# A decoder layer on eight cores: the projection and convolution of x in larger units, own tokens taken out of them, levels, seam and gate in two halves of channels

## The diff under test

The own tokens of xs are no longer projected by themselves: an xs unit is one channel tile for all 4 batches and all 256 tokens (1,024 columns in two PSUM banks; two units in turn), and its last 32 tokens a batch are the own ones. Only B and C keep own tiles. The first two units run in halves of two batches, the last, B, has 224 tokens a batch. Weights of two tiles are loaded ahead of the rest, and batch 0 is normalised before the statistics of batch 1. The own products with dt and D move from GpSimd to VectorE, where they read PSUM, and the copy of xs to SBUF goes. C.B of the past is computed as rows, copied, transposed and copied. Levels, seam, gate and own sums run in two halves of 256 channels.

```diff
-M_ORDER = (MB, *range(MZ), MC)
+M_ORDER = (0, 1, MB, MC, 2, 3)
-UNITS = [(m, pair) for pair in range(B // 2) for m in (MB, *range(MZ))]
-UNIT_BANKS = (6, 7, 2)
+UNITS = (*range(MZ), MB)
+UNIT_BANKS = (6, 4)
+CONVS = [(0, 0), (1, 0), (0, 1), (1, 1), (2, None), (3, None), (4, None)]
...
+            def fill_half(n, half):
+
+                pe.wait_ge(in_wx if n >= 2 else in_wx1, 16)
+                pe.wait_ge(hT_sb, 2 * half + 2)
+                if n >= 2:
+                    pe.wait_ge(unit_taps[HALO - 1], conv_done(n - 2, half))
+                for kd in range(KD):
+                    mm = pe.matmul(unit_psum(n)[:, batches(half), 0:tokens(n)], w_x[:, M_AT[UNITS[n]], kd, :],
+                                   hT[:, kd, batches(half), 0:tokens(n)], start=(kd == 0), stop=(kd == KD - 1))
+                mm.then_inc(unit_ps[half], 1)
...
+            def past_products():
+
+                pe.wait_ge(xc_ready, len(UNITS))
+                for b in range(B):
+                    mm = pe.matmul(PS[b * OWN:(b + 1) * OWN, CB_PAST_BANK, 0:PAST], bc_own[:, 1, b * OWN:(b + 1) * OWN],
+                                   xc[:, MB, b, 0:PAST], start=True, stop=True)
+                mm.then_inc(cb_rows_ps, 1)
...
             transpose_h(0)
+            keep_warm(WARM_START[1])
+            fill(0, 0)
             transpose_h(1)
...
+            fill(0, 1)
+            fill(1, 0)
             transpose_h(2)
             transpose_h(3)
-            pe.wait_ge(in_wx, 16)
-            past_channels(1)
+            fill(1, 1)
             step_sizes()
-            own_channels(0)
-            own_channels(1)
-            past_channels(2)
+            fill_half(0, 1)
+            fill_half(1, 1)
             own_step_sizes()
-            past_channels(3)
+            own_channels()
             exponents()
+            gate_values()
+            fill_half(2, 0)
+            fill_half(2, 1)
             past_weights()
...
+            own_by_token(0)
+            own_products()
+            fill_half(3, 0)
+            fill_half(3, 1)
+            past_by_token(0, 0)
+            past_by_token(0, 1)
+            fill_half(4, 0)
+            level(2, 0)
+            fill_half(4, 1)
+            past_by_token(1, 0)
+            own_by_token(1)
+            past_by_token(1, 1)
+            level(0, 0)
+            past_by_token(2, 0)
+            level(1, 0)
+            past_by_token(2, 1)
+            past_products()
+            past_by_token(3, 0)
+            past_products_turned()
+            level(2, 1)
+            past_by_token(3, 1)
+            seam(0)
+            level(0, 1)
+            level(1, 1)
+            seam(1)
...
+            own_silu(0)
+            act.wait_ge(z_ps, 1)
+            act.activation(z[:, :], PS[:, Z_BANK, :], ACT.Silu).then_inc(z_sb, 1)
+            first_tap(2, 0)
+            past_silu(0)
+            own_silu(1)
+            act.wait_ge(own_taps, 2 * HALO)
+            act.activation(bc_own[:, :, :], bc_own[:, :, :], ACT.Silu).then_inc(bc_own_ready, 1)
+            first_tap(2, 1)
...
+            first_tap(3, 1)
+            own_silu(2)
+            past_silu(2)
+            first_tap(4, 0)
+            own_silu(3)
+            first_tap(4, 1)
+            past_silu(3)
+            past_silu(4)
...
             token_stats(0)
+            normalised(0)
             token_stats(1)
-            normalised(0)
...
+            def unit_tap(i, tap):
+
+                n, half = CONVS[i]
+                mine = batches(half)
...
+                into = xc[:, UNITS[n], mine, tap:tokens(n)]
+                dve.scalar_tensor_tensor(into, unit_psum(n)[:, mine, 0:tokens(n) - tap], conv_w[:, UNITS[n], HALO - tap:TAPS - tap],
+                                         into, ALU.mult, ALU.add).then_inc(unit_taps[tap - 1], 1)
...
+            def own_steps(g):
+                dve.wait_ge(xs_own_ps, g + 1)
+                dve.wait_ge(dt_own_sb, 1)
+                dve.tensor_tensor(heads(half_hid(xsd[:, :], g)), heads(half_hid(PS[:, XS_BANK, :], g)),
+                                  over_head(half_heads(dt_own[:, 0, :], g)), ALU.mult).then_inc(xsd_ready, 1)
+
+            def own_base(g):
+                dve.wait_ge(coef_ready, 1)
+                dve.tensor_tensor(heads(half_hid(own_term[:, :], g)), heads(half_hid(PS[:, XS_BANK, :], g)),
+                                  over_head(half_heads(coef[:, :], g)), ALU.mult).then_inc(own_base_ready, 1)
...
+            unit_tap(4, 1)
+            own_steps(0)
+            unit_tap(4, 2)
+            unit_tap(4, 3)
...
+            unit_tap(5, 1)
+            own_base(0)
+            unit_tap(5, 2)
+            weigh_past(0, 0)
+            unit_tap(5, 3)
+            weigh_past(0, 1)
+            unit_tap(6, 1)
+            own_steps(1)
+            own_base(1)
+            unit_tap(6, 2)
+            last_level(0)
+            weigh_past(1, 0)
+            unit_tap(6, 3)
+            weigh_past(1, 1)
+            gated_level(0, 0)
+            weigh_past(2, 0)
+            gated_level(1, 0)
+            weigh_past(2, 1)
+            weigh_past(3, 0)
+            weigh_past(3, 1)
+            last_level(1)
+            gate(0)
+            add_own(0)
+            gated_level(0, 1)
+            gated_level(1, 1)
+            gate(1)
+            add_own(1)
```

More of the change, by code:

```diff
@@ L184, in decoder_layer @@
             "w_past_ready")
[L185 to L191, removed]
+        own_ps, own_tap3, own_taps, bc_own_ready, xc_own_ready, xc_ready = sems(
+            "own_ps own_tap3 own_taps bc_own_ready xc_own_ready xc_ready")
+        unit_ps, first_taps = [sem(f"unit_ps{half}") for half in range(2)], [sem(f"first_tap{half}") for half in range(2)]
+        unit_taps = [sem(f"unit_tap{tap}") for tap in range(1, TAPS)]
+        xs_own_ps, own_base_ready, cb_own_ps, cb_own_sb, cb_past_ps, cb_past_sb, cbm_ready, diag_ready, diag_sum = sems(
+            "xs_own_ps own_base_ready cb_own_ps cb_own_sb cb_past_ps cb_past_sb cbm_ready diag_ready diag_sum")
+        xsd_ready, src_ready, coef_ready, z_ps, z_sb, level_ps, term_ready, own_sum, y_own_ready, scale_ready = sems(
+            "xsd_ready src_ready coef_ready z_ps z_sb level_ps term_ready own_sum y_own_ready scale_ready")
         past_tok_ps, seam_ps, yz_seam_ready, yz_ready, sq_ready, ms_ready, rms_ready = sems(
@@ L204, in decoder_layer, with own_psum, tokens, batches @@
                 "dev_ready var_log gated og_ready o3_ps out_ready stored")
[L207 to L211, removed]
+        DT_BANK, Z_BANK, XS_BANK, CB_BANK, CB_PAST_BANK, O1_BANK = 2, 2, 2, 1, 7, 3
+        LEVEL_BANKS = ((4, 5, 3), (6, 2, 3))
+        SEAM_BANKS = (4, 5)
+        TOK_BANK = 0
+        YZT_BANKS = (0, 1)
         VAR_BANKS = (4, 6)
-        WARM_BANK = UNIT_BANKS[1]
+        WARM_BANK = UNIT_BANKS[0] + 1
+        HALF_HID = HID // 2
         OWN_TILE = B * (OWN + HALO)
-        def own_psum(m):
-            at = (m % 3) * OWN_TILE
-            return PS[:, 4 + m // 3, at:at + OWN_TILE].rearrange("p (b t) -> p b t", b=B)
+        def own_psum(i):
+            return PS[:, 0, i * OWN_TILE:(i + 1) * OWN_TILE].rearrange("p (b t) -> p b t", b=B)
+        def tokens(n):
+            return L if UNITS[n] != MB else PAST
         def unit_psum(n):
-            return PS[:, UNIT_BANKS[n % len(UNIT_BANKS)], 0:2 * PAST].rearrange("p (b t) -> p b t", b=2)
-        def past_units(n):
-            return sum(m != MB for m, _ in UNITS[:n])
+            bank = UNIT_BANKS[n % 2]
+            return PS[:, bank:bank + 2, :].rearrange("p a (b t) -> p (a b) t", b=2)
+        def batches(half):
+            return slice(0, B) if half is None else slice(2 * half, 2 * half + 2)
+        def conv_done(n, half):
+            return CONVS.index((n, half) if (n, half) in CONVS else (n, None)) + 1
+        def slot(b):
+            return b % 2 * (B // 2) + b // 2
+        def half_hid(ap, g):
+            return ap[..., g * HALF_HID:(g + 1) * HALF_HID]
         def heads(ap):
@@ L382, in exponents, with gate_values, own_by_token @@
                 mm.then_inc(ex_ps, 1)
+            def gate_values():
+                pe.wait_ge(in_z, 16)
+                pe.wait_ge(u_ready, 1)
+                pe.wait_ge(hT_own_ready, 1)
+                for kd in range(KD):
+                    mm = pe.matmul(PS[:, Z_BANK, :], hT_own[:, kd, :], w_z[:, kd, :], start=(kd == 0), stop=(kd == KD - 1))
+                mm.then_inc(z_ps, 1)
+            def own_by_token(g):
+                pe.wait_ge(xc_own_ready, 2 * g + 2)
+                if g == 0:
+                    pe.wait_ge(z_sb, 1)
+                else:
+                    pe.wait_ge(own_base_ready, 1)
+                for m in range(2 * g, 2 * g + 2):
+                    mm = pe.transpose(PS[:, XS_BANK, m * P:(m + 1) * P], xc_own[:, m, :], ident[:, :])
+                mm.then_inc(xs_own_ps, 1)
@@ new lines, in own_products @@
+            def own_products():
+                pe.wait_ge(bc_own_ready, 1)
```

(204 more changed lines are left out.)

300 lines of the change are left out of this document (93 added, 207 removed).

## The program it belongs to

```python
x = x + ssm(layernorm(x), ...)       # the change acts here
x = x + experts(layernorm(x), ...)
x = x + mix(layernorm(x), ...)

def ssm(x, ...):                     # x: 4 x 256 x 256, HID 512, 64 heads of 8, N 128
    zxbcdt = x @ W_in.T              # z 512, xBC 768, dt 64 channels
    xBC = silu(causal_conv4(xBC))    # xs 512, B 128, C 128 channels
    dt = softplus(dt_raw + dt_bias)
    # y[i] = sum over j <= i of (C_i . B_j) exp(cum_i - cum_j) dt_j xs_j
    y = y + D * xs
    yz = y * silu(z)
    return rmsnorm(yz) * norm_w @ W_out.T
```

## Baseline

| what | us |
|---|---|
| time, median of 2 runs (86.99 to 88.27) | 87.63 |
| the profiled execution's own time | 87.04 |
| its span, slowest core (8 cores: 84.1 to 85.3) | 85.3 |
| PE (TensorE) busy | 75.0 (88%) |
| DVE (VectorE) busy | 58.7 (69%) |
| POOL (GpSimd) busy | 39.1 (46%) |
| ACT (ScalarE) busy | 34.8 (41%) |
| taps of the units, DVE L926, 30 operations | 19.1 |
| own taps, DVE L917, 18 operations, in 14 to 56 us | 4.8 |
| last addition into yz begins | 53.33 |

### Its profile

One profiled execution on the slowest core, in us unless ns is written; L12 is line 12 of the kernel. 1 busy time (PEld: TensorE's weight loads), 2 busy tenths in 40 slices (PEclk: granted clock), 3 DMA queues, 4 the chain that ended last, 5 costly groups with the idle time before them and its releaser, 6 DMA issues.

```text
span 85.3 us, 1427 instructions; the slowest of 8 cores (84.1 to 85.3 us)
## 1 busy us (share of the span) xinstructions
PE 75.0 (88%) x510; PEld 54.9 (64%) x510; DVE 58.7 (69%) x161; ACT 34.8 (41%) x80; POOL 39.1 (46%) x63
## 2 busy tenths in 40 slices
PE   3941999999998979999999999995999969989870
PEld 3931798359456337675582545794998959987740
DVE  1238982679999999999989957253444445986540
ACT  6000615548579977872383500700020013372520
POOL 2033250788888724999999965022000020500400
PEclk9997556999999999999999999999999999999999
DMA  1989999999950000000000000000000000000001
GB/s 24 163 242 259 299 324 320 295 362 342 324 205 0 0 0 0 8 4 0 0 4 0 0 0 0 8 0 0 0 0 0 0 0 0 8 0 0 0 0 62
DMA packets 3319, 6.93 MB, mean 81 GB/s; under 512 B 496, under 2 KB 1520, under 8 KB 3184
## 3 DMA queue, kind: packets, MB, share of 16 engines
q1 hardware_dynamic: 3312, 6.84, 26.4%
HBM read 6.71 MB, written 0.13 MB: 80 GB/s over the span
## 4 chain that ended last, share of the span: by engine, by line
PE 55%; DVE 28%; DMA 5%; ACT 3%; issue 3%; POOL 1%; SPq 1%; DVEq 0%; ACTq 0%
PE PS L361 11%; DMA x_all<-in_packed 5%; DVE xc_own L917 5%; DVE xc L926 5%; PE PS L529 4%; PE PS L341 4%; PE PS L303 4%; PE PS L535 4%; PE PS L443 4%; PE PS L459 4%; PE PS L392 4%; PE PS L313 2%; PE PS L513 2%; PE PS L468 2%; DVE dta_from L958 2%
## 5 line engine op out<-in xcount | busy, mean ns | idle before, releaser
L926 DVE SCALAR_TENSOR_TENSOR xc<-PS,small,xc 128x446 f32<-128x446 f32 (+2 forms) x30 | 19.1, 673 | 2.7 <-ACT xc L590 2.4
L341 PE MATMUL PS<-before_own 128*128 128x128 f32 x102 | 14.7, 295 | 1.3 <-DVE before_own L873 1.3
L361 PE MATMUL PS<-hT,w_x 128*128 128x448 f32 x36 | 15.3, 547 | 0.4 <-DVE xc L926 0.4
L341 PEld LDWEIGHTS PS<-before_own 128*128 128x128 f32 x102 | 13.8, 210 | 1.7 <-DVE before_own L873 1.3
L361 PEld LDWEIGHTS PS<-hT,w_x 128*128 128x128 f32 x36 | 6.2, 190 | 5.2 <-issue 3.8
L590 ACT ACTIVATE xc<-PS,small 128x448 f32<-128x448 f32 x10 | 6.3, 626 | 5.0 <-PE PS L392 2.5
L628 ACT ACTIVATE xc<-xc 128x448 f32<-128x448 f32 x10 | 5.5, 575 | 6.0 <-DVE xc L926 6.0
L757 POOL TENSOR_TENSOR rs<-ve,mhalf 128x2 f32<-128x2 f32 x4 | 3.0, 743 | 7.9 <-DVE ve L884 7.9
L303 PE MATMUL PS<-ident_sb,x_all 128*128 128x128 f32 x16 | 3.7, 397 | 3.1 <-DVE x_all L889 3.1
L833 POOL TENSOR_TENSOR src<-xsd,ex_slot 128x512 f32<-128x512 f32 x6 | 6.2, 1078 | 0.0
L879 DVE BATCH_NORM_STATS2 st<-x_all 128x6 f32<-128x256 f32 x8 | 3.0, 416 | 3.9 <-DMA x_all<-in_packed 3.9
(11 more groups left out here) (167 smaller groups left out, 141.7 us busy)
## 6 DMA issues: line engine op xcount, KB each, us to landing
x_all<-in_packed SPq DMA_DIRECT2D x4, 256.0 KB, 5.0
experts_w<-in_packed SPq DMA_DIRECT2D x1, 1024.0 KB, 12.1
w_x<-in_packed SPq DMA_DIRECT2D x1, 640.0 KB, 7.4
w_z<-in_packed SPq DMA_DIRECT2D x1, 512.0 KB, 8.5
w_out_sb<-in_packed SPq DMA_DIRECT2D x1, 512.0 KB, 10.3
w_qk<-in_packed SPq DMA_DIRECT2D x1, 512.0 KB, 12.6
cb_m<-in_packed SPq DMA_DIRECT2D x1, 448.0 KB, 9.5
rows<-in_packed SPq DMA_DIRECT2D x1, 288.0 KB, 8.8
```

Of the source, the lines that this page charges most:

```text
L341: pe.matmul(PS[:, WARM_BANK, 0:P], before_own[:, :], before_own[:, :], start=True, stop=True)
L361: mm = pe.matmul(unit_psum(n), w_x[:, M_AT[m], kd, :], hT[:, kd, 2 * pair:2 * pair + 2, 0:PAST], start=(kd == 0), stop=(kd == KD - 1))
L926: dve.scalar_tensor_tensor(mine[:, :, tap:], unit_psum(n)[:, :, 0:PAST - tap], conv_w[:, m, HALO - tap:TAPS - tap], mine[:, :, tap:], ALU. ...
```

## Timing with the edit

The kernel now needs 3.5% more time.

The changed kernel took 90.04 us (median of 11 runs, 89.79 to 90.21), the kernel before 88.32 (10 runs, 86.5 to 92.87). The ratio is 1.0347, 95% interval 1.03 to 1.0394: slower by about 3%. The ratio leaves out slow runs, in which some cores show a lower clock and a longer span, and the four runs of the kernel before that it keeps lie between 86.5 and 87.64 us with a mean of 87.0, so the loss is about 3.0 us and not the 1.7 between the two medians. The profiled execution took 90.01 us, its slowest span is 88.2 us where it was 85.3.

What follows compares the result with a forecast made beforehand. VectorE's convolution was taken to set the pace, with TensorE nearly full too. Start -1.6, VectorE's sum +0.7 and end +0.1 us gave -0.8 us on the profiled 87.0: 86.2 us, range 84.3 to 88.6.

Steps and rivals of the forecast that it cites:

- TensorE works as long on levels and seam in halves: End of the kernel: halving costs TensorE no time, but B projected last and two copies before the seam add about 0.1 us.
- A change pays only if it shortens VectorE's sum or starts it earlier, without making gaps: Between 20 and 46 us: VectorE's convolution sets the pace, with VectorE busy 9.67 us and TensorE 9.57 in 30 to 40 us.
- The strongest way to the other side: ScalarE's queue holds a first tap behind a SiLU waiting for VectorE, about 1.2 us at three places: 89 us; slower 0.19.
- The start: Before VectorE's first tap: batch 0 normalised first and first weights split off start the projection earlier, about -1.6 us.
- VectorE's sum: VectorE's convolution taps and added work: -2.3 us from larger taps, +3.0 from moved products, split levels and following taps; net +0.7 us.
- taps that follow their own predecessor: VectorE's convolution: each such tap pays about 0.09 us, some 1 us in all, within the +3.0 us.

## Review

### Why the prediction was wrong

The prediction was 86.2 us, a gain of 0.8; the change made the kernel 3.5% slower, 90.04 us, a loss of about 3.0 us. The main cause is a wait that the change gives TensorE: at 42 us it stands idle for 2.22 us until VectorE has emptied a PSUM bank (among the same steps the kernel before idled 0.2 us), its granted clock then falls to half on five of eight cores, and they end 1.5 us later for it. With seven dummy products in that wait, which change no dependency, the clock stayed at 0.998 or more on all eight cores of the profiled execution and the kernel took 88.33 us: 1.7 of the 3.0 us went. The rest goes with the order of TensorE's work, as told below.

- **"TensorE works as long on levels and seam in halves", about +0.1 us for the whole end: failed.** The sum took the work at full clock and without a wait in it: three 256-column products that take 1.46 us on a core that kept its clock took 2.67 on one that fell. The prediction looked for holes on VectorE alone and had no term for a hole on TensorE. Without the fall the halves are not quite free either: two levels and the seam took 5.8 and 2.1 us where they had taken 5.5 and 1.9. The page "TensorE: Matmul & The Clock Gate" of the Trainium skill says under "What's actually happening" that the array runs at 1.2 GHz unless recent work has released it to 2.4. The trace agrees: after the wait, which ended at 44.59 us, the granted clock was 0.52 in 46 to 48 us, while three other cores with the same wait stayed at 1.00.
- **"A change pays only if it shortens VectorE's sum or starts it earlier, without making gaps": right, but the sum then put no gap in.** VectorE idled 2.88 us before unit 2, the third channel tile of xs. That is the second cause: it ate the gain. With the product z of the gate projected behind units 2 and 3 instead of ahead of them, GpSimd's work fitted to it, and the dummy products kept, the idling fell to 0.90 us and the kernel took 86.2 us. The two causes touch: with this order, nothing was left of TensorE's wait beside the dummy products, where 0.66 us had been.
- **The strongest way to the other side was a gap at the right place, for the wrong reason.** The prediction laid the gap to ScalarE's ordered queue, about 1.2 us at each of three places, 89 us. There was one large gap, and moving the first tap ahead in ScalarE's queue left 2.67 us of it and cost about 1 us elsewhere. TensorE set it: it has no hole from 12 to 34 us, and z (1.9 us) stood ahead of unit 2. With half of z's product left out the idling fell by 0.9 us on most cores, and the time as well. The kernel before already had TensorE busy 9.57 us of 10 at that point, so its order should have been followed operation by operation as VectorE's sum was.
- **The start: right in direction, too large.** Minus 1.6 us was forecast; the first tap came at 12.3 to 13.9 us on the eight cores, and at 13.1 to 14.8 before, 0.9 us earlier on average. And it was not shown that a start counts in full: in the kernel before, the core with the last first tap (14.80 us) has a span of 84.9 us, and the one with the first (13.07) 84.7. In the changed kernel a late core stays late: cores 3 and 0 both fell, and the 1.3 us between their first taps are the 1.3 us between their spans.
- **VectorE's sum: a small rise was forecast, and it fell.** Plus 0.7 us was forecast; its busy time went down by 1.1 us, from 58.7 to 57.6. The large taps were sized well (1.27 us for 1,020 columns, 0.74 for 510). But the prediction charged 1 us for taps that follow their own predecessor to the changed kernel alone, and the kernel before paid it too: its taps of the units average 0.67 us, not the 0.61 of the sum.

In all, 90.04 us fell by 1.7 with the dummy products and by another 2.1 with the new order, GpSimd's part in it included, to 86.2. That this is the very time forecast is chance: the forecast knew neither remedy, took too much for the start and too little from VectorE. Some 0.3 us of the 2.1 are the start: the median span of the eight cores fell by 1.8 us only (85.6 to 83.9), and in the last kernel's execution no core made its first tap later than 13.0 us, where it had been 13.7. These runs came from several chips, on which the changed kernel itself took 90.04 and 90.27 us. How the rest divides between TensorE's order and GpSimd's is not separated: with TensorE's new order alone the kernel took 88.81 us, as VectorE then waited 2.26 us for GpSimd at the end.

### What to carry to other kernels

When two engines are both nearly full, a sum for one of them is not a forecast: follow the order of the other, operation by operation, to the first place where the pacing engine waits, for a named releaser may only pass on another engine's delay. A wait of TensorE can have a second price behind it, in the clock of what follows (here 1.5 us on five of eight cores); a few dummy products in the wait tell in one run whether that price is paid. And where the metric is the slowest core, a core's late start or lower clock counts as far as nothing behind it takes it up.

### What the runs showed of the hardware that was not expected

A wait of 2.22 us, the same on all eight cores, brought TensorE to half clock on five of them in one execution and six in another, and left the others at full clock, so one core's profile would have shown only one side of it. With 0.66 us of the wait left beside the dummy products none fell in the profiled execution.

The mean clock of a core does not tell the price; the place of the fall does. The kernel before also has five cores with a mean clock of 0.960 to 0.980, and in 10 to 14 us they read 0.50 to 0.77. They ended at 84.1 to 85.3 us, and the three cores at 1.000 at 84.7 to 84.8.

At the start the granted clock did not show what the products did: in the changed kernel the first four transposes took 1.09 us on core 3 and 0.63 on core 2, the first projection 1.84 and 1.10, and the windows of both cores read 1.00 throughout. Four more dummy products ahead of them, with the seven in the wait, brought the first taps of the eight cores to between 12.5 and 13.2 us.
